# Five borders between the stages of a four-part graph network: statistics read from PSUM, a load moved, a tile halved, table switches, steps moved

## What was changed

Five edits. (1) Batch statistics of both batch norms are taken by VectorE from PSUM, without the bias, which is added to the mean afterwards; ScalarE's `copy_hidden` waits for the statistics of its half (`stat_done`), so that bank reads are in order. In the second layer the last copy is behind the statistics. (2) The load of the first half of the scores is issued behind the store of tile 7, not of tile 8. (3) The output layer's last tile is combined, copied, multiplied, normed and stored in halves of two graphs, the last applies split between ScalarE and VectorE. (4) Behind the first two roots of the third norm stands a sigmoid of a spare column. (5) The first four recurrent steps are issued on each engine in the last turns of the graph layers, with other PSUM banks. Five semaphores of the setup become counts of one.

```diff
 hidden_layer, on_act, copy_hidden:
-                        act.wait_ge(hid_done, 2 * t + k + 1)
+                        act.wait_ge(stat_done, 2 * t + k + 1)
                         act.activation(HP[:, k, ds(t * TC, TC)], pHid[s][k][:, :], ACT.Identity,
                                        bias=vec[:, V_B1 + k:V_B1 + k + 1]).then_inc(hp_done, 1)
                 in_turns(NT, [(0, copy_mix), (1, copy_hidden)])
 hidden_layer, on_dve, stats:
-                        dve.wait_ge(hp_done, 2 * t + k + 1)
-                        dve.bn_stats(st1[:, k, t, :], HP[:, k, ds(t * TC, TC)]).then_inc(stat_done, 1)
+                        dve.wait_ge(hid_done, 2 * t + k + 1)
+                        dve.bn_stats(st1[:, k, t, :], pHid[s][k][:, :]).then_inc(stat_done, 1)
                 in_turns(NT, [(0, low), (1, stats), (0, vectors), (0, count_lower)])
...
 second_layer, on_dve:
                 def copy(t, s, j, at):
+                    if t < NT - 1:
+                        keep(t, s)
...
                 def stats(t, s, j, at):
-                    dve.wait_ge(op_done, t + 1)
-                    dve.bn_stats(st2[:, t, :], tile_of(OP, t)).then_inc(stat_done, 1)
+                    dve.wait_ge(out_done, t + 1)
+                    dve.bn_stats(st2[:, t, :], pOut[s][:, :]).then_inc(stat_done, 1)
-                in_turns(NT, [(1, stats), (0, copy), (0, take_small), (0, count_ends)])
+                in_turns(NT, [(0, stats), (0, copy), (0, take_small), (0, count_ends)])
...
+                keep(NT - 1, (NT - 1) % 2)
...
 recurrence, on each engine:
+                return in_head(visit, 16), lambda: [(0, in_tail(visit, over(visit)))]
...
 scores, on_act:
                     n2.root(act, t, s)
+                    if t < 2:
+                        act.activation(spare_gate[:, t:t + 1], eps[:, :], ACT.Sigmoid)
...
 output_layer, stores:
+                    if t == NT - 1:
+                        for half, done in ((slice(2, TB), last_dve), (slice(0, 2), last_act)):
+                            sp.wait_ge(done, 2)
...
 the queue's program:
-                    if t == 8:
+                    if t == 7:
                         load_scores(0)
```

More of the change, by code:

```diff
@@ L292, in adj_resnorm_kernel @@
         logs = sb("logs", [P, EC])
+        spare_gate = sb("spare_gate", [P, 2])
         n2, n3 = Norm(top, "n2", eps[:, 0:1]), Norm(top, "n3", eps[:, 0:1])
@@ L438, in adj_resnorm_kernel @@
         early_chain, affine_chain = sem("early_chain"), sem("affine_chain")
-        ident_ok, ones_ok, adjT_sb, vec_ok, hat_ok = (sem(n) for n in ("ident_ok", "ones_ok", "adjT_sb", "vec_ok", "hat_ok"))
+        ident_ok, front_sb = sem("ident_ok"), sem("front_sb")
+        ONES_SB, DIAG_SB, DEG_SB, ADJ_T_SB, SCALED_SB, HAT_T_SB, VEC_SB = range(1, 8)
         mix_done, hid_done, low_done, hp_done, turned_ps, turned_sb, sorted_ps, edges_sb, rank_ok, perm_ok = (
@@ L444, in adj_resnorm_kernel, with affine @@
         weights_ps, weights_sb, high_chain, lw_split = (sem(n) for n in ("weights_ps", "weights_sb", "high_chain", "lw_split"))
-        def affine(dve, link, mv, aff, gamma, beta, aff_ok):
+        def affine(dve, link, mv, aff, bias, gamma, beta, root_done, aff_ok):
+            link(dve.tensor_tensor(mv[:, :, 0], mv[:, :, 0], bias, ALU.add))
+            dve.wait_ge(root_done, 1)
             link(dve.reciprocal(aff[:, :, 1], aff[:, :, 0]))
@@ L455, in setup @@
             adj_in, w1_in, vec_in = (sem(n) for n in ("adj_in", "w1_in", "vec_in"))
-            front_ps, norm_ok, deg_ok, deg_root, scaled_ok = (
-                sem(n) for n in ("front_ps", "norm_ok", "deg_ok", "deg_root", "scaled_ok"))
+            front_ps, deg_root = sem("front_ps"), sem("deg_root")
             ADJ_T, COLS, W1_T, HAT_T, VEC = range(1, 6)
@@ L479, in on_pool @@
                                    base=0, pattern=[[-1, P]], channel_multiplier=1).then_inc(ident_ok, 1)
-                pool.wait_ge(adjT_sb, 1)
+                pool.wait_ge(front_sb, ADJ_T_SB)
                 for k, (op, base, mult, step) in enumerate(((ALU.is_equal, 0, 1, -1), (ALU.is_gt, 0, 1, -1), (ALU.is_gt, 0, -1, 1))):
@@ L489, in on_pe @@
                 pe.transpose(pA[:, 0:P], A_sb[:, :], ident[:, :]).then_inc(front_ps, 1)
-                pe.wait_ge(norm_ok, 1)
-                pe.wait_ge(ones_ok, 1)
+                pe.wait_ge(front_sb, DIAG_SB)
+                pe.wait_ge(front_sb, ONES_SB)
                 pe.matmul(pL[:, 0:1], A_norm[:, :], ones[:, 0:1], start=True, stop=True).then_inc(front_ps, 1)
@@ L496, in on_pe @@
                 ins.then_inc(front_ps, 1)
-                pe.wait_ge(scaled_ok, 1)
+                pe.wait_ge(front_sb, SCALED_SB)
                 pe.transpose(pA[:, P:2 * P], scaled[:, :], ident[:, :]).then_inc(front_ps, 1)
@@ L503, in on_act @@
             def on_act(act):
-                act.wait_ge(deg_ok, 1)
+                act.wait_ge(front_sb, DEG_SB)
                 act.activation(deg[:, 5:6], deg[:, 4:5], ACT.Sqrt).then_inc(deg_root, 1)
@@ L510, in on_dve @@
                 dve.memset(a_heads[:, :], 0.0)
-                dve.memset(ones[:, :], 1.0).then_inc(ones_ok, 1)
+                dve.memset(ones[:, :], 1.0).then_inc(front_sb, 1)
                 dve.wait_ge(adj_in, 16)
@@ L515, in on_dve @@
                 link(dve.tensor_tensor(A_norm[:, :], A_sb[:, :], ident[:, :], ALU.add))
-                dve.tensor_tensor(diag_p[:, :], A_norm[:, :], ident[:, :], ALU.mult).then_inc(norm_ok, 1)
+                dve.tensor_tensor(diag_p[:, :], A_norm[:, :], ident[:, :], ALU.mult).then_inc(front_sb, 1)
                 link(dve.tensor_reduce(deg[:, 0:1], A_norm[:, :], AX.X, ALU.add))
-                dve.wait_ge(norm_ok, 1)
+                dve.wait_ge(front_sb, DIAG_SB)
                 link(dve.tensor_reduce(deg[:, 1:2], diag_p[:, :], AX.X, ALU.add))
@@ L522, in on_dve @@
                 link(dve.tensor_tensor(deg[:, 3:4], deg[:, 2:3], pL[:, 0:1], ALU.add))
-                dve.reciprocal(deg[:, 4:5], deg[:, 3:4]).then_inc(deg_ok, 1)
+                dve.reciprocal(deg[:, 4:5], deg[:, 3:4]).then_inc(front_sb, 1)
                 dve.wait_ge(front_ps, ADJ_T)
-                dve.tensor_copy(adjT[:, :], pA[:, 0:P]).then_inc(adjT_sb, 1)
+                dve.tensor_copy(adjT[:, :], pA[:, 0:P]).then_inc(front_sb, 1)
                 dve.wait_ge(deg_root, 1)
-                dve.tensor_scalar(scaled[:, :], A_norm[:, :], deg[:, 5:6], None, ALU.mult).then_inc(scaled_ok, 1)
+                dve.tensor_scalar(scaled[:, :], A_norm[:, :], deg[:, 5:6], None, ALU.mult).then_inc(front_sb, 1)
                 dve.wait_ge(front_ps, W1_T)
@@ L602, in mix @@
                     if t == 0:
-                        pe.wait_ge(hat_ok, 1)
+                        pe.wait_ge(front_sb, HAT_T_SB)
                     pe.wait_ge(x_in_a[t % X_SLOTS], 16 * (t // X_SLOTS) + 16)
@@ L615, in hidden @@
                     else:
-                        pe.wait_ge(vec_ok, 1)
+                        pe.wait_ge(front_sb, VEC_SB)
                     for k in range(2):
@@ L661, in vectors @@
                     if t == 3:
-                        dve.wait_ge(vec_ok, 1)
+                        dve.wait_ge(front_sb, VEC_SB)
                         dve.tensor_tensor(lstm_b[:, :], vec[:, V_BIH:V_BHH], vec[:, V_BHH:V_ALL], ALU.add)
@@ L684, in on_dve @@
                     dve.bn_aggr(mv1[:, k, :], st1[:, k, :, :]).then_inc(var_done, 1)
-                dve.wait_ge(root_done, 1)
-                affine(dve, link, mv1, aff1, vec[:, V_G1:V_G1 + 2], vec[:, V_BE1:V_BE1 + 2], aff1_ok)
+                dve.wait_ge(var_done, 2)
+                affine(dve, link, mv1, aff1, vec[:, V_B1:V_B1 + 2], vec[:, V_G1:V_G1 + 2], vec[:, V_BE1:V_BE1 + 2], root_done, aff1_ok)
                 dve.wait_ge(turned_ps, 1)
@@ L809, in copy, with keep @@
                 def copy(t, s, j, at):
+                    if t < NT - 1:
+                        keep(t, s)
+                def keep(t, s):
                     dve.wait_ge(out_done, t + 1)
@@ L1194, in on_dve @@
                 return [(1, agg_low), (6, low), (4, a2), (2, a1), (2, sum_picked)]
-            return on_pool, on_pe, on_act, on_dve
+            return on_pool, on_pe, on_act, on_dve, agl_done, h1p_done
         def recurrence():
-            pG = BANK[0:4], (BANK[4], BANK[7], BANK[5], BANK[6])
+            SETS = (0, 1, 2, 3), (4, 7, 5, 6)
+            HEAD_BANKS = (0, None, 2, 3), (4, None, 0, 2), (3, None, 4, 0), (2, None, 3, 4)
+            HEAD = len(HEAD_BANKS)
             lo_done = cell_lo_done
@@ L1265, in __init__ @@
                     self.slot, self.place = n % 2, PLACE[self.pi, self.k]
-                    self.banks = pG[1] if n >= ONE_SET else pG[self.slot]
+                    self.at = HEAD_BANKS[n] if n < HEAD else SETS[1] if n >= ONE_SET else SETS[self.slot]
                     self.fresh = n < 2
@@ L1280, in recurrence, with in_head, stage, act_on @@
                 for q, g in enumerate(ts.gates):
```

(127 more changed lines are left out.)

11 lines of the change are left out of this document (6 added, 5 removed).

## What the kernel has to compute

```python
# batchnorm(x): (x - mean(x, 0)) * rsqrt(var(x, 0) + 1e-5) * gamma + beta, over all 64*128 rows
agg = einsum('nm,bmd->bnd', A_hat, x).reshape(-1, 128)
h   = relu(batchnorm(agg @ W1.T + b1, g1, be1))                 # 256 wide
x   = layernorm(x + batchnorm(h @ W2.T + b2, g2, be2))
x   = layernorm(x + conv(x))       # three products with W[k], mixed by parts of adj
h   = relu(adj @ (x @ Wg0 + bg0)); h = relu(adj @ (h @ Wg1 + bg1))
for p in 1, 2, 3, 4:               # windows of p rows
    h[last row of each window] = lstm_last(h's windows of p rows)
x   = layernorm(x + h)
e   = sum(leaky_relu(Q[src] + K[dst]) * a) + log(adj[src, dst] + 1e-8)     # 256 edges, 4 heads
x   = layernorm(x + segment_sum(segment_softmax(e, src) * V[dst], src) @ W_out.T)
```

## The kernel as it stood

| | |
|---|---|
| time, median of 3 (lowest, highest) | 631.73 us (631.04, 631.88) |
| profiled execution, time / span | 632.14 us / 630.3 us |
| TensorE busy | 600.9 us, 95% |
| VectorE, ScalarE, GpSimd busy | 514.0, 471.7, 163.2 us |
| chain that ended last, by engine | TensorE 83%, ScalarE 7%, VectorE 6% |
| ScalarE's last apply, L148, 64 of them | 482 ns each |

### One profiled run, no edit

How to read it: one execution, slowest core, us unless ns; L and a number is a source line. 1 busy time by engine, 2 the same in 40 slices (tenths; PEclk the granted TensorE clock), 3 DMA queues, 4 the chain that set the end, 5 groups by cost and what they waited for, 6 DMA issues and landing times.

```text
span 630.3 us, 11300 instructions
## 1 busy us (share of the span) xinstructions
PE 600.9 (95%) x3806; PEld 519.4 (82%) x3806; DVE 514.0 (82%) x1443; ACT 471.7 (75%) x870; POOL 163.2 (26%) x259
## 2 busy tenths in 40 slices
PE   7999979999999999999999999999996998999994
PEld 5884469999989986788899899887776887888894
DVE  4997869888578869999898887877889897758995
ACT  3888778888774478888788676666589898856765
POOL 3224429898662000000000000000224765300000
PEclk9999989999999999999999999999998999999998
DMA  5443012111000000000000000000000000001222
GB/s 146 136 119 99 2 42 60 52 51 35 2 2 1 1 1 1 2 0 1 2 1 1 2 1 1 1 2 0 1 1 2 3 6 13 4 14 51 69 68 84
DMA packets 32784, 16.93 MB, mean 27 GB/s; under 512 B 1964, under 2 KB 32728, under 8 KB 32728
## 3 DMA queue, kind: packets, MB, share of 16 engines
q1 hardware_dynamic: 31672, 15.69, 8.7%
q10 hardware_dynamic: 1056, 0.52, 0.3%
HBM read 11.76 MB, written 4.46 MB: 26 GB/s over the span
## 4 chain that ended last, share of the span: by engine, by line
PE 83%; ACT 7%; DVE 6%; issue 2%; DMA 1%; SPq 1%; POOL 0%; ACTq 0%
PE banks L1321 35%; PE banks L966 6%; PE banks L741 4%; PE banks L1634 3%; PE banks L608 3%; PE banks L1516 2%; PE banks L1141 2%; PE banks L1505 2%; PE banks L1647 2%; PE banks L1131 2%; PE banks L1113 2%; PE banks L947 2%; PE banks L948 2%; PE banks L949 2%; ACT G L1331 2%
## 5 line engine op out<-in xcount | busy, mean ns | idle before, releaser
L1331 ACT ACTIVATE G<-banks,lstm_b 128x512 f32<-128x512 f32 (+1 forms) x252 | 152.9, 636 | 49.3 <-PE banks L1321 40.1
L1321 PE MATMUL banks<-T_hi,WT_hi 128*128 128x512 f32 (+1 forms) x252 | 94.8, 376 | 1.2 <-DVE S_lo L1378 0.6
L1321 PE MATMUL banks<-T_lo,WT_hi 128*128 128x512 f32 (+1 forms) x252 | 93.8, 372 | 0.0
L1321 PE MATMUL banks<-T_hi,WT_lo 128*128 128x512 f32 (+1 forms) x252 | 93.8, 372 | 0.0
L1453 POOL TENSOR_TENSOR hs<-T_hi,T_lo 128x512 f32<-128x512 f32 x16 | 21.4, 1339 | 260.3 <-DVE T_lo L1378 252.2
L1370 DVE TENSOR_TENSOR G<-G 128x512 f32<-128x512 f32 (+1 forms) x72 | 46.9, 652 | 15.9 <-ACT G L1337 14.6
L120 DVE BATCH_NORM_STATS2 n_st<-z 128x6 f32<-128x128 f32 x256 | 55.9, 281 | 2.2
L1321 PEld LDWEIGHTS banks<-T_hi,WT_hi 128*128 128x128 f32 x252 | 47.3, 188 | 10.9 <-ACT G L1331 1.1
L1321 PEld LDWEIGHTS banks<-T_hi,WT_lo 128*128 128x128 f32 x252 | 47.5, 188 | 8.3
L1321 PEld LDWEIGHTS banks<-T_lo,WT_hi 128*128 128x128 f32 x252 | 47.4, 188 | 7.2
L1321 PE MATMUL banks<-S_hi,WT_hi 128*128 128x512 f32 (+1 forms) x144 | 51.9, 361 | 0.0
(11 more groups left out here) (248 smaller groups left out, 1569.0 us busy)
## 6 DMA issues: line engine op xcount, KB each, us to landing
xs_c<-in_x_dram SPq DMA_DIRECT2D x16, 256.0 KB, 2.8
out_dram<-os_ SPq DMA_DIRECT2D x16, 256.0 KB, 2.3
xs_a<-in_x_dram SPq DMA_DIRECT2D x14, 256.0 KB, 2.9
Wn<-in_L_gnn_Wih_dram SPq DMA_DIRECT2D x4, 256.0 KB, 3.6
score_rows<-sT SPq DMA_DIRECT2D x64, 4.0 KB
Wn<-in_L_gnn_Whh_dram SPq DMA_DIRECT2D x3, 256.0 KB, 5.0
xs_a<-in_x_dram ACTq DMA_DIRECT2D x2, 256.0 KB, 4.0
eT<-score_rows SPq DMA_DIRECT2D x2, 128.0 KB, 2.0
```

What stands on the lines that cost most here:

```text
L1321: ins = pe.matmul(cols(ts.banks[g], ts), w, h, start=(i == 0), stop=(i == len(parts) - 1))
L1331: act.activation(cols(G[:, ts.slot, g, :], ts), cols(ts.banks[g], ts), ACT.Tanh if g == G_ else ACT.Sigmoid, bias=lstm_b[:, 4 * ts.pi + g: ...
```

## On the chip

Change in run time: +1.5%.

| | before | after |
|---|---|---|
| time, median (lowest, highest), 4 runs each | 631.81 us (631.04, 634.84) | 641.33 us (640.96, 643.15) |
| ratio, 95% interval | | 1.0147 [1.0109, 1.0186] |
| span of the profiled execution | 630.3 us | 639.1 us |

The kernel became 1.5% slower: 9.5 us by the medians, 8.8 us by the two profiled spans. The forecast was 640.6 us.

A forecast was written before the change was run, and what follows sets the result against it. TensorE was taken to set the pace almost everywhere, but the change to close a ScalarE-VectorE loop in the hidden layer: 631.7 + 16.4 - 7.5 = 640.6 us, 8 in 10 between 635 and 646; slower 0.89.

The forecast's parts named there:

- the ring: Hidden layer: ScalarE and VectorE wait for each other in turn; 3.46 us a turn, 16.4 us added over 14 turns.
- The gains: Waits removed at borders outside the hidden layer's loop and at its end: together 7.5 us less.
- hidden layer and its border: Hidden layer: 16.4 us added over the 14 turns from tile 1 to tile 15; its end gains perhaps 0.2 us.
- second layer's end, convolution: End of the second layer: the 0.76 us copy is lost from the path.
- early recurrent steps: Graph layers: the steps fill only the small TensorE gaps between 224 and 248 us, a gain of 0.5 us.
- sigmoid behind the roots: Behind two roots: ScalarE, 99% busy, spared one of two 1.28 us table loads each; 2.1 us gained less spare operations.
- scores' load one tile earlier: First half's scores arrive about a turn earlier; 2.2 of TensorE's 2.5 us wait for the scan removed.
- last tile in halves: Output layer's last tile: shorter copy, product, add and statistics, and four applies of 0.48 us split; about 1.7 us gained.
- a fall of TensorE's clock in the hidden layer: Hidden layer: TensorE busy only two thirds of each turn, so the clock might fall and add more time; no size given.

## Looking back

### Why the prediction was right

**The main cause, shown.** The kernel is slower because taking the hidden layer's statistics from PSUM closed a ring between the orders of two engines. In turn u ScalarE executes copy_mix(u) (the mixed tile out of PSUM), then copy_hidden(u-1) (the hidden products of the tile before), and in the next turn copy_mix(u+1); VectorE executes low(u) (the rounding rest of the mixed tile), then statistics(u-1). The change made copy_hidden(u-1) wait for statistics(u-1), which stand behind low(u), which waits for copy_mix(u). The layer's turn went from 2.29 to 3.12 us, and the second layer's first product from 50.98 to 62.27 us: 11.3 us on the path. That edit alone, in the kernel before, gave 644.3 us (1.0175 of the kernel before); with it undone in the changed kernel the time was 631.0 us (0.999); and with the statistics still read from PSUM but copy_hidden issued one turn later it was 630.2 us (0.995), with a turn of 2.30 us. So the order is the cause, not the source of the statistics: one took 685 ns from PSUM and 693 ns from SBUF. The forecast had named this ring as what would make the kernel slower, and this mechanism was right.

**Why the copy has to wait at all.** Both read the same bank. The Trainium skill, "PSUM — Partial Sum Buffer", section "PSUM bank collisions raise a hardware error", says that two engines must not use one bank and quadrant at the same time, reads included. No run here shows it: wherever both read the bank, the reads were kept in order.

**The size of the ring was too large.** The forecast summed durations to 3.46 us a turn and 16.4 us in all; measured were 3.12 us, 11.7 us for 14 turns, and 11.3 us at the border. The step that failed is adding up the shown durations end to end: VectorE's `low` began at 27.75 us and showed 0.69 us, but the first statistics began at 28.35, 0.60 later, and ScalarE's next copy_mix began at 30.26 us, 0.11 us before the end shown for the second copy. Overlaps of 0.08 to 0.11 us at three places of the ring, where an engine goes on to its own next instruction, and two handovers between the engines of 0.03 to 0.04 us make up most of the difference. The Trainium skill, "ScalarE: Activation LUTs", section "What ACT_TABLE_LOAD costs", gives 93 ns for the overlap of two activations back to back; the 1.29 us that two copies of 0.69 took here agree with it.

**The gains were too large by as much, so the total came out right by two errors.** The ring and its border were forecast 4.9 us too costly, and everything else together 4.8 us too favourable; that the sum came within 1 us of the measured time is luck. From stage to stage, by the two profiles (borders: the second layer's first product, the graph layers' first product, the end of the recurrence's main block, the second tile's gather of the scores, the first and the last combine of the output layer):

| step | forecast, us | measured, us |
|---|---|---|
| hidden layer and its border | +16.2 | +11.3 |
| second layer's end, convolution | -0.8 | +0.4 |
| early recurrent steps | -0.5 | +0.8 |
| sigmoid behind the roots | -2.1 | -0.4 |
| scores' load one tile earlier | -2.2 | -2.6 |
| output layer's turns | 0 | +1.1 |
| last tile in halves | -1.7 | -1.8 |
| sum | +8.9 | +8.8 |

- *The load and the last tile* (2.2 and 1.7 us forecast) came out nearly as forecast in the profiles: TensorE's wait for the softmax's scan fell from 2.5 to 0.4 us, and from the last combine to the end it took 9.1 us instead of 10.9. Neither edit was undone by itself.
- *The roots*: ScalarE's busy share of 99% was read as "what ScalarE saves, the end saves". Two table loads of 1.28 us were spared by the sigmoids, but VectorE became the one that ends last (14.8 us on the chain instead of 6.8), and without the sigmoids the stretch was only 0.40 us longer. The Trainium skill, "ScalarE: Activation LUTs", in the section named above, adds a drain of about 1.38 us to a load of 1.283 us. The load agrees with this trace, 1.28 us; the drain does not, for the next activation started 0.01 us behind the load (483.37 to 483.38 us).
- *The second layer's end*: the 0.76 us copy left the chain, but the root now waited behind ScalarE's copies of weights (from 91.02 us; statistics done at 91.46, root at 91.98). From the layer's last product to the convolution's first it took 13.1 us before and 14.0 after, the clock being at 1.2 GHz from 83 to 87 us before (transposes) and from 100 to 104 us after (dense products); in four variants that keep this edit the clock held there, and it took 12.3 to 12.4 us. How much of that the edit itself is worth stays open, since the kernel before was not seen there at full clock.
- *The early steps* were to fill small gaps of TensorE and made one: put between the graph layers' products, they delay the layers' last rounding rest, which the fifth step needs, and TensorE waits 2.9 us. With the four steps put back behind the layers, the stretch from the layers' first product to the recurrence's last was 306.5 us instead of 307.6.
- *The output layer's turns* were overlooked: the change also swapped two waits ahead of TensorE's product and two ahead of ScalarE's copy, and the turn went from 3.62 to 3.73 us. With the former order back it was 3.62 us.

**The price that was feared and did not come.** The forecast named a fall of TensorE's clock in the hidden layer as a risk. The clock did not fall there, though TensorE was busy only 6.0 to 6.9 us of each 8: every such stretch from 16 to 56 us shows 1.00.

### What to carry to other kernels

Before a wait is moved from one engine to another, write the two engines' orders side by side and look for a ring: if A's next item waits for B's last and the other way round, the turn is close to the sum of the ring's items (here 3.12 us of 3.33), however low the busy shares are. Shifting one item by a turn opened it here, and the turn was 2.30 us again. Count a spared instruction as gained only as far as the engine that ends second, and a filled gap only when what is filled in doesn't delay what the next stage waits for.

### What the runs showed of the hardware that was not expected

- Which wait stands first mattered: the same two waits in the other order, on TensorE's product and on ScalarE's copy, lengthened a turn of 3.62 us by 0.11 us, with no product or copy added: the copy started 0.05 us later behind what it waited for, and the product's weight load 0.06 us later. Why the order matters stays open.
- The same 2.9 us gap of TensorE, made by the early recurrent steps, left the clock at 2.4 GHz in one profiled execution and was followed by 3 to 7 us at 1.2 GHz in four others. The stretch from the layers' first product to the recurrence's last, 307.6 us where the clock held, was 309.1, 309.2, 309.2 and 310.4 us there, so the drop costs 1.5 to 2.8 us in a stage that TensorE bounds.
